# A tile's expert weights reach their slot by a VectorE copy instead of a DMA, and GpSimd's pause is longer

## The edit

The first matmul's weights and its bias (w1 and b1, 516 columns) are copied from `w_pack` to `stage_w` by VectorE, which reads the expert's number into a register and addresses the source by it. VectorE does this four tiles ahead, between its other operations for the tiles. b2 is no longer staged: the residual reads it from `w_pack` by the same register. SyncE's loop has no staging any more, so all row loads of a group follow each other. One semaphore counts the staged tiles. The memset between GpSimd's scatters covers 400 columns instead of 256.

```diff
     PACK = HID + HC + D
+    STAGED = HID + HC
     WEIGHT_SLOTS = 6
+    STAGES = 4
...
-    PAUSE = 256
+    PAUSE = 400
...
-        stage_w = sb("stage_w", [P, WEIGHT_SLOTS, PACK])
+        stage_w = sb("stage_w", [P, WEIGHT_SLOTS, STAGED])
...
-        w_staged = [sem(f"w_staged{w}") for w in range(WEIGHT_SLOTS)]
+        w_staged = sem("w_staged")
...
             sp.wait_ge(fillers_stored, 16)
-            sp.wait_ge(pack_loaded, 48)
...
-            def stage_weights(f, i, n):
-                expert = load4(sp, ENGINE.SP, expert_of[f], i, E - 1)
-                for j in range(n):
-                    m = number(f, i + j)
-                    if m >= WEIGHT_SLOTS:
-                        freed = m - WEIGHT_SLOTS + 1
-                        sp.wait_ge(h_done, freed)
-                        sp.wait_ge(relu_done, freed)
-                        sp.wait_ge(residual_ready, freed)
-                    w = m % WEIGHT_SLOTS
-                    sp.dma_start(stage_w[:, w:w + 1, :],
-                                 w_pack[:, bass.ds(expert[j], 1), :]).then_inc(w_staged[w], 16)
...
                     sp.wait_ge(tabled, list_no[f, g] + 1)
-                    if g == 1:
-                        stage_weights(f, *quads[0])
                     wait_landed(sp, pool_no["rows", (f, g), groups[f, g][1] * R - 1])
                     if g == LAST:
                         sp.wait_ge(pads_stored, 16 * E * (f + 1))
-                    load_rows(f, *quads[0])
-                    for q in range(1, len(quads) + 1):
-                        if q < len(quads):
-                            load_rows(f, *quads[q])
-                        if q >= 2 or g > 1:
-                            stage_weights(f, *quads[q - 1])
-                        if g == LAST - 1 and q == len(quads):
-                            store_pads(f)
+                    for quad in quads:
+                        load_rows(f, *quad)
+                    if g == LAST - 1:
+                        store_pads(f)
...
+                def stage_weights(i):
+
+                    if i % QUAD == 0:
+                        if i in listed:
+                            dve.wait_ge(tabled, listed[i] + 1)
+                        for j, value in enumerate(load4(dve, ENGINE.DVE, expert_of[f], i, E - 1)):
+                            expert[i + j] = value
+                    n = number(f, i)
+                    if n >= WEIGHT_SLOTS:
+                        dve.wait_ge(relu_done, n + 1 - WEIGHT_SLOTS)
+                    nc.vector.tensor_copy(stage_w[:, n % WEIGHT_SLOTS, :],
+                                          w_pack[:, bass.ds(expert[i], 1), 0:STAGED]).then_inc(w_staged, 1)
...
                 def add_residual(i):
                     n, s = number(f, i), ring(f, i)
-                    w = n % WEIGHT_SLOTS
-                    dve.wait_ge(w_staged[w], 16 * (n // WEIGHT_SLOTS + 1))
...
-                        out=residual[:, n % 3, :], in0=stage_w[:, w, HID + HC:PACK], scalar=0.5,
+                        out=residual[:, n % 3, :], in0=w_pack[:, bass.ds(expert[i], 1), STAGED:PACK], scalar=0.5,
...
+                for i in range(STAGES):
+                    stage_weights(i)
                 for i in range(DEEP):
                     stage(i)
...
                         stage(i + DEEP)
+                    if i + STAGES < WORK:
+                        stage_weights(i + STAGES)
...
+            dve.wait_ge(pack_loaded, 48)
             experts(0, {})
...
-                    pe.wait_ge(w_staged[w], 16 * (n // WEIGHT_SLOTS + 1))
+                    pe.wait_ge(w_staged, n + 1)
```

More of the change, by code:

```diff
@@ L774, in stage @@
                                             ALU.subtract, ALU.mult).then_inc(x_staged, 1)
+                listed = {spans[k][0]: list_no[k] for k in spans if k[0] == f}
+                expert = {}
+                def stage_weights(i):
[9 more added lines that the diff above has]
+                                          w_pack[:, bass.ds(expert[i], 1), 0:STAGED]).then_inc(w_staged, 1)
                 def copy_xT(i):
```

## The computation

```python
    logits = xf @ gate_w.T + gate_b
    top1 = jnp.argmax(logits, axis=-1)
    for e in range(n_experts):
        h = jax.nn.relu(xf @ w1[e].T + b1[e])      # 128 -> 512
        y = h @ w2[e].T + b2[e]                    # 512 -> 128
        out = out + jnp.where((top1 == e)[:, None], y, jnp.zeros((), y.dtype))
```

## The kernel as it stood

| | |
|---|---|
| median of 3 runs | 605.03 us (602.6 to 608.22) |
| profiled execution: time / span | 605.25 us / 603.5 us |
| mean granted TensorE clock | 0.856 of full |
| busy: TensorE matmul | 473.7 us (78%) |
| busy: VectorE | 318.3 us (53%) |
| busy: ScalarE | 271.3 us (45%) |
| busy: GpSimd | 354.8 us (59%) |
| DMA | 90.23 MB, mean 150 GB/s |

### Its profile

How to read it: one execution, slowest core, us unless ns; L and a number is a source line. 1 busy time by engine, 2 the same in 40 slices (tenths; PEclk the granted TensorE clock), 3 DMA queues, 4 the chain that set the end, 5 groups by cost and what they waited for, 6 DMA issues and landing times.

```text
span 603.5 us, 13538 instructions
## 1 busy us (share of the span) xinstructions
PE 473.7 (78%) x3914; PEld 436.5 (72%) x3914; DVE 318.3 (53%) x1229; ACT 271.3 (45%) x862; POOL 354.8 (59%) x557
## 2 busy tenths in 40 slices
PE   2998066779995999936798869676979579799995
PEld 1997065668995999924576748555979469789994
DVE  1557832224653565614689956975565144355551
ACT  0321022224653455514889756562544134535552
POOL 1078888887662666650000183585877876456665
PEclk9999996677998999986888975765889679979999
DMA  8933252345673776519000010214555436477750
GB/s 232 341 102 135 84 198 92 112 149 200 220 250 114 264 259 216 181 45 263 2 1 2 7 52 20 98 61 129 175 183 217 133 103 251 145 251 245 244 187 20
DMA packets 73191, 90.23 MB, mean 150 GB/s; under 512 B 11517, under 2 KB 49666, under 8 KB 72992
## 3 DMA queue, kind: packets, MB, share of 16 engines
q1 hardware_dynamic: 63760, 71.24, 35.3%
q0 software_dynamic: 8640, 17.52, 9.0%
q10 hardware_dynamic: 720, 0.60, 0.4%
HBM read 23.82 MB, written 19.62 MB: 72 GB/s over the span
## 4 chain that ended last, share of the span: by engine, by line
PE 44%; DVE 15%; another core or an unknown queue 12%; issue 10%; POOL 6%; DMA 5%; ACT 4%; SPq 2%; ACTq 0%; POOLq 0%; DVEq 0%
PE classes L1051 13%; PE bank L1040 8%; PE classes L1040 5%; POOL out_x L456 4%; PE classes L996 4%; PE bank L986 3%; PE bank L1089 3%; PE bank L1030 2%; DMA out_x<-y_rows,tile_rows 2%; DVE row_max L865 2%; DVE probs L867 2%; DVE stats_sb L595 1%; PE classes L1110 1%; PE bank L1124 1%
## 5 line engine op out<-in xcount | busy, mean ns | idle before, releaser
L448 POOL DMA_INDIRECT sorted_rows<-x_sb,rows x128 | 124.9, 976 | 150.0 <-DVE rows L700 124.8
L1051 PE MATMUL classes<-w_sb,hT 128*128 x1136 | 164.6, 292 | 17.3 <-DVE y_rows L795 11.3
L485 ACT ACTIVATE hT<-bank,stage_w 128x128 f32<-128x128 f32 x380 | 107.6, 371 | 156.4 <-PE bank L1040 68.8
L1051 PEld LDWEIGHTS classes<-w_sb,hT 128*128 128x128 f32 x1136 | 149.1, 205 | 24.3 <-issue 23.9
L1040 PE MATMUL bank<-xT,stage_w 128*128 128x128 f32 x760 | 110.1, 291 | 9.8 <-issue 9.4
L1040 PEld LDWEIGHTS bank<-xT,stage_w 128*128 128x128 f32 x760 | 100.9, 207 | 12.4 <-issue 12.4
L456 POOL DMA_INDIRECT x<-y_rows,tile_rows x71 | 69.8, 983 | 48.2 <-DVE y_rows L803 38.3
L456 POOL DMA_INDIRECT out_x<-y_rows,tile_rows x71 | 69.9, 984 | 45.4 <-issue 23.0
L779 DVE COPY xT<-bank 128x128 f32<-128x128 f32 x142 | 40.4, 286 | 102.4 <-PE bank L1030 53.8
L441 POOL MEMSET pause<- 128x256 f32 x269 | 90.7, 337 | 0.1
L795 DVE SCALAR_TENSOR_TENSOR y_rows<-classes,residual 128x128 f32<-128x128 f32 x142 | 40.9, 288 | 72.7 <-remote 38.8
(11 more groups left out here) (115 smaller groups left out, 548.9 us busy)
## 6 DMA issues: line engine op xcount, KB each, us to landing
stage_w<-w_pack SPq DMA_DIRECT2D x142, 322.0 KB
tile_rows<-sorted_rows SPq DMA_DIRECT2D x142, 68.0 KB
x_sb<-x SPq DMA_DIRECT2D x16, 268.0 KB, 5.2
x_sb<-in_x SPq DMA_DIRECT2D x16, 256.0 KB, 5.2
w_pack<-in_w SPq DMA_DIRECT2D x1, 2048.0 KB, 9.0
w_sb<-in_w SPq DMA_DIRECT2D x1, 2048.0 KB
sorted_rows<-x_sb,rows POOLq DMA_INDIRECT x128
sorted_rows<-filler SPq DMA_DIRECT2D x17, 68.0 KB
```

The lines of the kernel that those rows point to most:

```text
L448: pool.indirect_dma_start(out=sorted_rows, out_offset=bass.IndirectOffsetOnAxis(ap=rows[k][:, t:t + 1], axis=0), in_=x_sb[:, groups[k][0] ...
L485: last = nc.scalar.activation(hT[:, n % HIDDEN, c, :], bank[n % HIDDEN][:, c * P:(c + 1) * P], ACT.Relu, bias=stage_w[:, n % WEIGHT_SLOTS, ...
L1051: last = nc.tensor.matmul(bank[4 + n % 2][:, 0:D], hT[:, n % HIDDEN, c, :], w2_sb[:, bass.ds(expert[i], 1), c, :], start=(c == 0), stop=(c ...
```

## Timing with the edit

Run time went down by 4.4%.

On the chip of the prediction the kernel after took 576.29 us (median of 10 runs, 575.68 to 581.45) beside 603.6 us before (10 runs, 601.12 to 608.36). The ratio is 0.956, with a 95% interval of 0.952 to 0.959: faster by 4.4%. The profiled execution of after took 581.95 us, just above the longest of the ten, with a span of 580.1 us.

A forecast was written before the change was run, and what follows sets the result against it. The prediction took GpSimd's scatters and pauses, at up to 1.64 us an item, as the new limit: 605 - 14 - 14 + 3 = 580 us, set to 578 because the memset's true growth is below the bound, range 562 to 596.

The forecast's parts named there:

- the experts wait for weights: Between 77 and 127 us, and around 460 to 500 us, the experts wait for weights, not for an engine.
- the pause as a pure cost: Between GpSimd's scatters the longer memset adds at most 0.19 us, taking an item from 1.45 to 1.64 us.
- the VectorE copies as the whole gain: In the tile loop, VectorE copies of 516 columns replace 142 queue transfers of 322 KB on which the experts were said to wait.
- the limit that takes over: GpSimd's scatters and pauses, at 1.64 us an item, bound the kernel once the weights are off the queues.
- The first output: In the first FFN, the first output scatter moves from 126.5 to 136 us, after some 50 scatters back to back.
- the last of the first FFN: In the first FFN, 71 outputs at 1.64 us end at 252 us instead of 266, 14 us less.
- An item: On GpSimd, one scatter and its pause go from 1.45 us to at most 1.64 us.
- The second term: In the second FFN, output starts at about 440 us and 57 outputs end at 584 instead of 598, 14 us less.
- the +3: Between the FFNs, the row scatters that precede the second FFN add 3 us.
- A copy: On VectorE, the 516-column copy was allowed 0.5 us, making about 1.6 us a tile, below TensorE's 1.95.
- VectorE's two waits for loaded rows: The two waits for tile_rows, 16.8 us in all, should go because SyncE issues row loads and pads early.
- The strongest way to a slower kernel: VectorE's copies and GpSimd hold each other up in SBUF: an item costs 2.1 us, total 635 us; slower had chance 0.06.

The follow-up runs named there:

- the second chip: Chip on which the unchanged kernel after was measured again: 580.96 us beside 603.54 us for the kernel before, ratio 0.964.

## Looking back

### Why the time came out as forecast, and for the wrong reason

**The main cause.** What had starved the tiles was late signals from TensorE to ScalarE and VectorE while GpSimd's scatters followed each other too closely. The memset of 400 columns relieves that; taking the weights off the queues alone hardly does. With the pause alone lengthened in the kernel before, the time fell from 603.54 to 563.89 us; the whole change on the same chip took 580.96 us. In the kernel before, GpSimd issued scatters every 1.46 us. ScalarE and VectorE had 178.5 us of waits for TensorE that ended over 1.5 us after the product that they waited for, and such waits were 12% of the chain that ended last. From 77 to 127 us the signals that they waited for were 7.8 us late (median). With 1.58 us or more from one scatter to the next the waits are 0.5 us in the changed kernel, and TensorE runs 309 matmuls from 77 to 127 us instead of 182. With the pause alone the waits are 36.6 and 83.0 us in two measurements, and the delay in that stretch 1.5 and 2.9 us. That the pause is what feeds TensorE there is shown by changing it alone; that it does so by way of the signals is read from the traces.

**The step that failed: "the experts wait for weights".** The prediction read the thin stretch from 77 to 127 us, where TensorE has little work, as slow transfers of weights, from a row of 5.61 us that was issue and waiting on SyncE. No wait of TensorE in the kernel before ended on a landing of weights. With the weights copied by VectorE and the pause left at 256 columns, that stretch still had only 199 matmuls. With weights by DMA and 400 columns it had 322 and 346, against 182 before. Adding 142 idle transfers of the old size to the kernel after left its ratio to before at 0.950.

**The second step that failed: the pause as a pure cost.** The prediction charged the memset with up to 0.19 us an item and gave it no benefit. The cost is real, and the shorter memset of 328 columns shows it, at 569.64 us against 580.96 for the 400 of the change. The benefit is as real: with VectorE's copies in place the ratio is 0.966 at 256 columns, 0.945 at 328 and 0.956 or 0.964 (two measurements) at 400. At 256 the late signals cost the time, at 400 GpSimd's queue does.

**The third: the VectorE copies as the whole gain.** Alone, with 256 columns, they bring 3.4% (592.89 us beside 614.34). Freeing SyncE alone, with ScalarE issuing the transfers, brings 1.5%, so it may be a part of that; the rest is not explained. On top of 400 columns the copies cost 17.1 us. The two parts do not add: 3.4% for the copies alone and 6.3% for the pause alone, but 3.6% for both on the chip where the pause alone gave 6.3% (ratios 0.964 and 0.937).

**What held.** GpSimd was forecast as the limit that takes over, and it has 49% of the chain of the changed kernel (39% on the second chip). The first output was forecast for 136 and came at 137.2; the last of the first FFN was forecast for 252 and came at 257.6. An item, that is one scatter and its pause, was forecast at 1.64 us and came at 1.72 (120.4 us over 70 gaps). The terms were -14, -14 and +3 for the first FFN, the second, and the stage between. The trace has -8.6, -11.7 and -3.1: each FFN gave less, by 5.4 and 2.3 us, and the stage between gave a little where a loss was booked, 6.1 us the other way. The second term already started the outputs at 440 us instead of 437.7, so most of the +3 was counted twice. That these errors nearly cancel is luck. That the forecast of 578 us could come near 576.29 at all is because GpSimd's queue sets the end once TensorE is fed, whatever had starved it. A limit that was read rightly hid a cause that was read wrongly.

**VectorE's load.** A copy was allowed 0.5 us and took 0.628 on average (0.414 at the least). TensorE still ran without a gap, 30.00 of 30 us from 150 to 180, so VectorE did not become the limit. It came closer to it than forecast: 27.39 us busy for 16 tiles (272 matmuls, 17 a tile), 1.71 us a tile instead of 1.6. VectorE's two waits for loaded rows (tile_rows) were to go and shrank from 16.8 to 11.1 us (15.2 on the second chip). The strongest way to a slower kernel, copies and GpSimd holding each other up, is what made the memset 529 ns on average, where it is 459 without the copies. It added 0.24 us to a memset that started during a copy and 0.07 us to the mean, not the 0.46 an item that 635 us would have needed.

**TensorE's clock** followed the starvation. From 100 to 127 us its granted share was 0.64 before, when it ran 91 matmuls, and 0.87 after with 170. With the VectorE copies alone it was 0.60 with 68. So part of a starved stretch's length is products at 2.07 us instead of 1.06 for the same eight matmuls, the lower of the two levels of 1.2 and 2.4 GHz.

**What stays open** is why TensorE's signals come late. The runs show that it depends on the gap between GpSimd's scatters (none to speak of at 328 columns beside VectorE's copies, most of it at 256), that it follows the place of the short gap (with 400 columns ahead of the row scatters only, TensorE starves as soon as the outputs start), and that DMA traffic adds some but isn't needed for it: 17.5 us with the idle transfers in the kernel after, 36.6 and 83.0 with weights by DMA and 400 columns. With the pause alone at 400 columns, ScalarE and VectorE waited 140 times for a signal that was over 0.2 us late and came between scatters less than 2.3 us apart. Of these signals 117 came between 0.1 us before and 0.2 us after the end of GpSimd's memset, as if they were let go once an item. What holds them was not tested. Every longer gap here was made by a longer memset, so the gap and the memset are not told apart, and 328 columns were not tried with weights by DMA.

### What to carry to other kernels

Where the chain holds time that the profile gives to no releaser, compare the end of the producer with the start of the consumer, and pair the two by their tile, not by their place in the timeline: a signal that is late by microseconds is a cause of its own, and here taking the copies off the DMA queues did not cure it. If it falls in stretches of back-to-back indirect DMAs, space these out first and find the smallest gap that does it, since every column beyond lengthens GpSimd's queue. And measure the parts of a change apart even when the sum comes out as forecast: here one part brought 39.7 us and the other took 17.1 back.

### What the runs showed of the hardware that was not expected

- With an indirect DMA of 128 rows every 1.46 us from GpSimd, TensorE's semaphore signals reach ScalarE and VectorE 8.5 and 7.7 us late in the places shown, while the DMA share of that stretch is 0.33; those of the other engines come within 0.04 us. At one every 1.58 to 1.81 us ScalarE starts 0.04 us after the product in the place shown. The step between is sharp: beside VectorE's copies there are 155.6 us of late waits at 256 columns, 8.3 at 328 and at most 0.5 at 400.
- A memset of 400 columns takes 0.46 us (median), and 0.70 us when it starts while a VectorE copy of 516 columns runs; one that starts ahead of the copy is not lengthened (0.45 us in the place shown); that copy takes 0.414 us at the least and 0.982 at the most.
- 46.8 MB of SBUF-to-SBUF transfers beside the scatters were free within the interval (0.950 against 0.956 and 0.964 without them, on other chips).
